# Setup, last slots and first recurrent step reordered; x turned raw; W_ih's halves kept in DRAM; one more wait on GpSimd

### Which function is being tuned?

```python
x = x + attention(x, cond)      # rms-norm of x, modulated by cond; 16 heads; o + o @ W_out
x = x + grid_sample(x, cond)    # two taps, at columns that cond gives
x = x + GRU(h0=cond, inputs=x)  # gi = x @ W_ih + b_ih, gh = h @ W_hh + b_hh, 64 steps
x = x + rk4_scan(q0=cond, p0=cond, drive=x)  # i_couple = tanh(q) @ coupling.T, 4 stages a step
```

```python
y = xf * rsqrt(mean(xf * xf, -1) + EPS)
xn = y * g_norm * (1.0 + scale) + shift      # scale, shift = split(cond @ W_emb + b_emb)
qkv = xn @ W_qkv
```

### Which lines change?

- x is transposed as it is (four transposes a pair instead of eight, since its normalised copy is not transposed any more). A fifth transpose spreads the rows' roots 1/rms along the free axis; ScalarE copies them out of PSUM (`keep_rs`), VectorE multiplies the turned x by them (`scale_x`), GpSimd does the multiplication and addition of the modulation (it did the addition alone; for the first pair VectorE does both).
- W_ih is loaded, scaled and split in slots 16 to 27, one piece a slot like W_hh, and the halves are stored to a DRAM buffer. Six transfers bring them back in the last slot, once W_qkv is no longer used.
- Setup: the small vectors are loaded as rows by ScalarE's queue and turned by one transpose instead of being laid along the partitions by GpSimd's queue. Two pieces of W_qkv and W_out's low half go from VectorE to GpSimd. The order of VectorE, ScalarE and TensorE up to slot 3 is new, and the work for the taps and the seeds goes into later slots.
- The last slot and the drain are written out: samples, mixes and projections in another order, `cell_from_condition` in three parts, the banks psA and psB swapped for the recurrence, other room for the last pair's sampling matrices.
- The first RK4 stage of step 0 is done ahead, between the GRU's first gate products and those of the second step.
- GpSimd's `drift` (W = Q - Z) waits for VectorE's E1 too.

The core of the diff:

```diff
-    yt = [front[:, 2 + u, :] for u in range(2)]
+    rsB = sb("rsB", [PART, PART])
+    split = [front[:, 2 + u, :].bitcast(F16).rearrange("p (i n) -> p i n", i=2) for u in range(2)]
...
+    def wr_source(k):
+        W, k = (W_hh, k) if k < 3 * KC else (W_ih, k - 3 * KC)
+        return W[k // 3 * PART:(k // 3 + 1) * PART, k % 3 * D:(k % 3 + 1) * D]
+
+    def wr_piece(k, i):
+        return Whh[:, i, k // 3, k % 3 * D:(k % 3 + 1) * D] if k < 3 * KC else split[k % 2][:, i, :]
...
+        def store_wih(k):
+            sp.wait_ge(wr_lo, k + 1)
+            n = k - 3 * KC
+            sp.dma_start(wih_dram[n // 3 * PART:(n // 3 + 1) * PART, :, n % 3 * D:(n % 3 + 1) * D], split[k % 2][:, :, :])\
+                .then_inc(wih_out[k % 2], 16)
...
         def load_wih(g):
+            sp.wait_ge(qkv_done, (NP - 1) * 3 + g + 1)
             if g == 0:
-                sp.wait_ge(whh_lo, WHH_PIECES)
-            elif g == 1:
-                sp.wait_ge(xy_T, NP)
-            else:
-                sp.wait_ge(xn_ready, NP)
-                sp.wait_ge(ssq_done, NP * 2)
-                sp.wait_ge(qkv_done, (NP - 1) * 3)
-            for c in range(KC):
-                sp.dma_start(wih32[g][c], W_ih[c * PART:(c + 1) * PART, g * D:(g + 1) * D]).then_inc(wih_in[g], 16)
+                for u in range(2):
+                    sp.wait_ge(wih_out[u], 3 * KC // 2 * 16)
+            for i in range(2):
+                sp.dma_start(Wih[:, i, :, g * D:(g + 1) * D],
+                             wih_dram[:, i, g * D:(g + 1) * D].rearrange("(c p) n -> p c n", p=PART)).then_inc(S_["wih_in"], 16)
 
         def slot(pair, i):
             if p := pair(3):
                 load_x(p)
...
-        with nc.allow_non_contiguous_dma("small vectors, laid along the partitions"):
-            pool.dma_start(bemb[:, :], b_emb.rearrange("(c p) -> p c", p=PART)).then_inc(small_in, 16)
-            pool.dma_start(gnorm[:, :], g_norm.rearrange("(c p) -> p c", p=PART)).then_inc(small_in, 16)
...
+        def low_wv(k):
+            pool.wait_ge(wv_hi, k - 2 * KC + 1)
+            nc.gpsimd.tensor_tensor(wq_piece(k, 1), wq32_piece(k), wq_piece(k, 0), ALU.subtract).then_inc(wv_ready, 1)
...
+        def modulate(p):
+            pool.wait_ge(xr_done, p.n + 1)
+            for mod, op, done in ((modA, ALU.mult, xa_done), (modB, ALU.add, xb_done)):
+                nc.gpsimd.tensor_tensor(xa[:, :, :, :], xa[:, :, :, :],
+                                        mod[:, :, bass.ds(p.n * 2, 2)].unsqueeze(3).broadcast_to([PART, KC, 2, T]), op).then_inc(done, 1)
+                if mod is modA:
...
+        for vector, n in ((b_emb, 2 * KC), (g_norm, KC), (b_ih, 3 * KC), (b_hh, 3 * KC), (bias, KC)):
+            act.dma_start(vrows[at:at + n, :], vector.rearrange("(c p) -> c p", p=PART)).then_inc(rows_of_v_in, 16)
...
+        def high_wr(k):
+            act.wait_ge(wr_in[k % 4], 16 * (k // 4 + 1))
+            wr_free(act, k)
+            a(wr_piece(k, 0), stage[k % 4], scale=WS).then_inc(wr_hi, 1)
...
+        def keep_rs(p):
+            act.wait_ge(xy_T, p.n + 1)
+            need(act, xr_done, p.n)
+            a(rsB[:, :], rsT).then_inc(rs_kept, 1)
+
         def keep_xT(p):
-            act.wait_ge(xy_T, p.n + 1)
+            act.wait_ge(xr_done, p.n + 1)
             for b in range(2):
...
         def scale_x(p):
-            dve.wait_ge(rs_step, (p.n + 1) * STEPS)
-            dve.wait_ge(x_in[p.u], p.half * 16 + 16)
-            need(dve, xy_T, p.n - 1)
-            v.tensor_scalar(yt[p.u][:, :], xtok[p.u][:, :], rs[:, X], WS, ALU.mult, ALU.mult).then_inc(y_done, 1)
+            dve.wait_ge(rs_kept, p.n + 1)
+            need(dve, xn_ready, p.n)
+            v.tensor_tensor(xa[:, :, :, :].rearrange("p c b t -> p c (b t)"), xT.rearrange("p c b t -> p c (b t)"),
+                            rsB[:, :].unsqueeze(1).broadcast_to([PART, KC, PART]), ALU.mult).then_inc(xr_done, 1)
...
+        for i in range(NP - 1):
+            slot(*pairs_at(i))
+
+        build(N3, 0, (0, 1))
+        low_qk(N1, 0)
+        low_qk(N1, 1)
+        build(N3, 0, (2, 3))
+        sums_qk(N0, 0)
+        least(N1)
+        subtract_least(N1)
+        sums_qk(N0, 1)
+        means(QK, N0, None)
+        low_p(N2, 0)
+        newton(NP + 1, QK)
+        low_p(N2, 1)
+        scale_qk(N0)
+        low_o(N2)
+        sum_p(N1)
+        invert_sum(N1)
         low_qk(N0, 0)
         low_qk(N0, 1)
-        build(N2, 1, range(KC))
+        build(N3, 1, range(KC))
+        residual(N2)
+        low_v(N0)
         least(N0)
         subtract_least(N0)
         low_p(N1, 0)
         low_p(N1, 1)
         sum_p(N0)
         invert_sum(N0)
+        weigh_taps(N3, 0)
         low_o(N1)
-        weigh_taps(N2, 0)
-        weigh_taps(N2, 1)
-        build(N1, 0, range(KC))
-        residual(N1)
+        build(N2, 0, range(KC))
+        weigh_taps(N3, 1)
         low_p(N0, 0)
         low_p(N0, 1)
+        residual(N1)
+        build(N2, 1, range(KC))
+        low_o(N0)
+        weigh_taps(N2, 0)
+        build(N1, 0, range(KC))
+        residual(N0)
+        weigh_taps(N2, 1)
         build(N1, 1, range(KC))
-        low_o(N0)
-        for c in range(2, KC):
-            low_wih(0, c)
-        low_wih(2, 0)
-        low_wih(2, 1)
-        residual(N0)
-        low_wih(2, 2)
-        low_wih(2, 3)
+        build(N0, 0, range(KC))
         weigh_taps(N1, 0)
-        build(N0, 0, range(KC))
+        build(N0, 1, range(KC))
         weigh_taps(N1, 1)
-        build(N0, 1, range(KC))
         weigh_taps(N0, 0)
         weigh_taps(N0, 1)
...
         def turn_x(p):
-            pe.wait_ge(y_done, p.n + 1)
             pe.wait_ge(x_in[p.u], p.half * 16 + 16)
             need(pe, exp_done, p.n - 2)
             need(pe, xT_kept, p.n)
-            need(pe, xa_done, p.n)
-            for n, src in enumerate((xtok[p.u], yt[p.u])):
-                for c in range(KC):
-                    last = nc.tensor.transpose(psB[:, n, c * PART:(c + 1) * PART], src[:, c * PART:(c + 1) * PART], ident[:, :])
-            last.then_inc(xy_T, 1)
+            for c in range(KC):
+                nc.tensor.transpose(psB[:, 0, c * PART:(c + 1) * PART], xtok[p.u][:, c * PART:(c + 1) * PART], ident[:, :])
+            pe.wait_ge(rs_step, (p.n + 1) * 3)
+            nc.tensor.transpose(rsT, rs[:, X].broadcast_to([PART, PART]), ident[:, :]).then_inc(xy_T, 1)
...
+        turn_x(FIRST2[0])
+        for i in range(NP - 1):
+            slot(*pairs_at(i))
+
+        turn_qk(N1)
+        project(N0, 0)
+        scores(N1)
+        project(N0, 1)
+        turn_p(N2)
+        project(N0, 2)
+        mix(N2, 0)
+        mix(N2, 1)
         turn_qk(N0)
+        proj(N2)
         scores(N0)
         turn_p(N1)
-        sample(N2, 0)
-        sample(N2, 1)
+        sample(N3, 0)
+        sample(N3, 1)
         mix(N1, 0)
         mix(N1, 1)
+        pe.wait_ge(sub_done, short(N0))
+        for n in range(2):
+            mm(psB[:, n, :], Cp[:, 0, 0, 0:PART], Cp[:, 0, 0, :], start=True, stop=True).then_inc(S_["marked"], 1)
+        turn_p(N0)
         proj(N1)
-        turn_p(N0)
+        sample(N2, 0)
         mix(N0, 0)
         mix(N0, 1)
-        for n in range(2):
-            mm(psA[:, n, :], Cp[:, 0, 0, 0:PART], Cp[:, 0, 0, :], start=True, stop=True).then_inc(S_["marked"], 1)
+        sample(N2, 1)
         proj(N0)
+        cell_from_condition(0)
         sample(N1, 0)
         sample(N1, 1)
-        cell_from_condition()
+        cell_from_condition(1)
+        cell_from_condition(2)
         sample(N0, 0)
         sample(N0, 1)
-
...
             gate_products(Wih, xs, 1, range(GC // 2, 2 * KC)).then_inc(S["rz_done"], 1)
             gate_products(Wih, xs, 1, range(2 * KC, GC)).then_inc(S["gi_done"], 1)
+            stage(Pair(0, 0, 0), 0)
             gi_front(1)
             gi_back(1)
             gh_front(1)
             gh_back(1)
 
         def step(t):
-            stage(t, 0)
+            if t.n:
+                stage(t, 0)
             if has(t, 2):
                 gi_front(t.n + 2)
...
         def first():
+            a(Qs[0][:, :, :], condT[:, :, :]).then_inc(S["Q_done"], 1)
+            tanhs(Pair(0, 0, 0), 0)
             high_xs(0)
-            a(Qs[0][:, :, :], condT[:, :, :]).then_inc(S["Q_done"], 1)
-            high_xs(1)
+            square(Pair(0, 0, 0), 0)
             of_p(0)
             sigmoids(0)
             seed_rz(1)
+            high_xs(1)
             tanh_n(0)
             seed_n(1)
...
+            low_t(Pair(0, 0, 0), 0)
+            cubic(Pair(0, 0, 0), 0, Qs[0])
...
         def drift(n, u):
             pool.wait_ge(S["Q_done"], n + 1)
             pool.wait_ge(S["Z_done"], n + 1)
+            pool.wait_ge(S["E1_done"], n + 1)
             tt(W, Qs[u], Zp).then_inc(S["W_done"], 1)
```

(214 more changed lines are left out.)

340 lines of the change are left out of this document (168 added, 172 removed).

### Where does the old version spend its time?

One profiled execution on the slowest core, in us unless ns is written; L12 is line 12 of the kernel. 1 busy time (PEld: TensorE's weight loads), 2 busy tenths in 40 slices (PEclk: granted clock), 3 DMA queues, 4 the chain that ended last, 5 costly groups with the idle time before them and its releaser, 6 DMA issues.

```text
span 1612.0 us, 96146 instructions
## 1 busy us (share of the span) xinstructions
PE 1536.9 (95%) x42490; PEld 1368.9 (85%) x42490; DVE 1394.7 (87%) x3345; ACT 936.8 (58%) x2877; POOL 673.7 (42%) x829
## 2 busy tenths in 40 slices
PE   5799999999999998799999999999999999999995
PEld 4477777777777776699999999999999999999995
DVE  7788888888888888669899999999999999899997
ACT  5466667766666666255555555555555555555553
POOL 3244444444445544434344344334434433434432
PEclk9899999999999999899999999999999999999998
DMA  6112112111111122000000000000000000000001
GB/s 213 32 58 55 56 57 61 48 42 45 42 48 42 45 61 85 22 5 13 15 14 15 14 13 14 15 14 15 15 14 13 13 15 14 15 13 13 15 15 16
DMA packets 100578, 53.59 MB, mean 33 GB/s; under 512 B 77472, under 2 KB 85792, under 8 KB 100160
## 3 DMA queue, kind: packets, MB, share of 16 engines
q1 hardware_dynamic: 99712, 47.41, 11.8%
q0 software_dynamic: 448, 0.02, 0.1%
HBM read 30.56 MB, written 8.45 MB: 24 GB/s over the span
## 4 chain that ended last, share of the span: by engine, by line
PE 88%; DVE 6%; issue 3%; POOL 1%; ACT 1%; DMA 0%; POOLq 0%; DVEq 0%; ACTq 0%
PE psA L1239 34%; PE psB L1266 14%; PE psQ L984 12%; PE psB L1271 7%; PE psQ L1026 7%; PE psO L1054 5%; PE psO L1042 2%; PE psA L993 2%; PE psB L1008 2%; DVE room L659 1%; PE psA L966 1%; PE psB L1066 1%; DVE first L641 1%; DVE front L750 1%; DVE first L644 1%
## 5 line engine op out<-in xcount | busy, mean ns | idle before, releaser
L1239 PE MATMUL psA<-first,Wx 128*128 128x64 f16 x9216 | 295.5, 194 | 9.5 <-ACT psA L1303 3.9
L1266 PE MATMUL psB<-ts,Cp 128*128 128x64 f16 x8192 | 284.0, 194 | 11.7 <-ACT ts L1303 10.8
L1239 PEld LDWEIGHTS psA<-first,Wx 128*128 128x128 f16 x9216 | 281.7, 99 | 11.3 <-issue 7.1
L1239 PE MATMUL psA<-first,Whh 128*128 128x64 f16 x9072 | 286.6, 193 | 0.8
L1239 PEld LDWEIGHTS psA<-first,Whh 128*128 128x128 f16 x9072 | 273.8, 98 | 1.7 <-issue 1.6
L1266 PEld LDWEIGHTS psB<-ts,Cp 128*128 128x128 f16 x8192 | 258.5, 98 | 13.6 <-ACT ts L1303 11.7
L984 PE MATMUL psQ<-Wx,front 128*128 128x512 f16 x1152 | 267.9, 383 | 0.2 <-POOL front L389 0.2
L1303 ACT ACTIVATE ts<-qst 128x256 f16<-128x256 f32 x192 | 80.1, 417 | 311.9 <-DVE qst L1403 311.9
L984 PEld LDWEIGHTS psQ<-Wx,front 128*128 128x128 f16 x1152 | 111.0, 99 | 119.3 <-issue 4.5
L1536 POOL TENSOR_TENSOR en<-rz,dn 128x256 f32<-128x256 f32 x64 | 46.7, 730 | 289.5 <-issue 285.7
L1271 PE MATMUL psB<-ts,Cp 128*128 128x64 f16 x4096 | 163.4, 194 | 0.5
(11 more groups left out here) (188 smaller groups left out, 3037.2 us busy)
## 6 DMA issues: line engine op xcount, KB each, us to landing
front<-in_x SPq DMA_DIRECT2D x32, 256.0 KB, 2.6
rows<-rows_dram SPq DMA_DIRECT2D x64, 128.0 KB, 3.0
out<-ot SPq DMA_DIRECT2D x512, 16.0 KB, 1.8
x<-x SPq DMA_DIRECT2D x31, 224.0 KB
Whh<-in_L_cond_W_qkv SPq DMA_DIRECT2D x12, 256.0 KB, 11.5
room<-in_L_cond_W_hh SPq DMA_DIRECT2D x12, 256.0 KB, 3.1
front<-in_L_cond_W_ih SPq DMA_DIRECT2D x8, 256.0 KB, 4.2
Cp<-in_L_cond_W_emb SPq DMA_DIRECT2D x2, 512.0 KB, 4.7
```

Source lines behind the costliest of these rows:

```text
L1239: last = mm(o, W_[:, i, c, g * PART:(g + 1) * PART], src[:, j, c, :], start=False, stop=False, skip_group_check=True)
L1266: mm(psF[:, s % 2, m, :], Cp[:, i, c, m * PART:(m + 1) * PART], ts_[:, 0, c, :], start=(c == 0 and m == 0 and i == 0), stop=False, skip_gr ...
```

### How fast was the old version?

| | us |
|---|---|
| median of 3 runs (range) | 1611.16 (1605.98 to 1613.14) |
| the profiled execution, its own time | 1613.75 |
| its span in the trace | 1612.0 |
| TensorE matmuls busy | 1536.9 (95%) |
| VectorE busy | 1394.7 (87%) |
| ScalarE busy | 936.8 (58%) |
| GpSimd busy | 673.7 (42%) |
| TensorE busy, 0 to 80 us | 54.4 of 80 |
| TensorE busy, 400 to 600 us (slots) | 198.99 of 200 |
| TensorE busy, 630 to 700 us (end of the slots to the first step) | 49.9 of 70 |
| TensorE busy, 1000 to 1200 us (recurrence) | 199.62 of 200 |
| granted TensorE clock, whole span | 0.985 |

### Faster or slower?

Change in run time: -0.22%.

| | before | after |
|---|---|---|
| median of 20 runs (range), us | 1612.1 (1605.98 to 1619.95) | 1608.5 (1603.8 to 1612.09) |
| ratio after / before | | 0.9978, 95% interval 0.9968 to 0.9989 |
| span in the trace, us | 1612.0 | 1606.9 |
| TensorE matmuls busy, us | 1536.9 | 1525.0 |
| VectorE busy, us | 1394.7 | 1361.6 |

A forecast was written before the change was run, and what follows sets the result against it. TensorE was taken to bound the slots and the recurrence, waiting mostly for VectorE in setup and drain. Setup 7, slots 7, drain 8 and first step 2 sum to 24 us: 1611 - 24 = 1587 us, 1571 to 1604 in 8 of 10 cases.

The forecast's parts named there:

- TensorE bounds the slots: Slots: TensorE sets their length, so five transposes for eight save 0.39 us a slot, 12 us in 31, counted as 7.
- W_ih's twelve pieces fit into VectorE's idle time: Slots: VectorE has idle time enough for the twelve added pieces of W_ih; no cost of their own was counted.
- The roots' way through ScalarE: Slots: roots pass ScalarE before VectorE scales, ahead of scores VectorE releases barely in time; so 7 us counted of 12.
- Setup: Before the slots: small vectors land sooner (7.63 us wait), two W_qkv pieces leave VectorE, tap work moves behind slot 1; 7 us gained.
- Drain and first step: Drain: VectorE loses eight W_ih pieces, ScalarE twelve, other pairs' products fill gaps, 8 us; first step: one RK4 stage moves in, 2 us.
- GpSimd's wait for E1: Recurrence: it makes W later, but in a stage where TensorE has no idle time to give back; 0 us.
- feared delay of 0.6 us a step: Recurrence: late W makes VectorE delay each tanh, TensorE waits in 64 steps, 38 us, ending at 1625 us; slower overall 0.04.

### Why was the prediction wrong?

Forecast were 1587 us (1571 to 1604) and a gain of 24 us; measured were 1608.5 us and 3.6 us. The direction was right, the size was not. Main cause: what the change takes from TensorE in the slots is off the path that sets the slot. From the last sample of one slot to the scores of the next, VectorE's work is longer than TensorE's, and the change puts another twelve pieces (the low halves of W_ih, 0.68 us each) on just that path. With three unread transposes added to each pair's turn, so that TensorE had eight again, the kernel took 1608.9 us and its slots 19.22 us as before; with VectorE's weight piece moved into the time in which VectorE waits for TensorE's samples, it took 1602.2 us and its slots 18.88 us.

- **"TensorE bounds the slots": this step failed, 7 us forecast from the shorter turns, 3.6 us lost in the slots.** The prediction sized the transposes nearly rightly (0.39 us a slot; three fewer are 0.33 us) and counted 7 of 12 us as gained, because TensorE was busy. Its 199.62 of 200 us are those of the recurrence; the slots from 400 to 600 us had 198.99. But those are slots without a weight piece, where TensorE did set the length. In the twelve slots with a W_hh piece TensorE waited 0.2 us for VectorE each time already; they lasted 19.22 us before and last 19.22 us after.
- **"W_ih's twelve pieces fit into VectorE's idle time": this step failed.** VectorE was idle 17% of the time (400 to 600 us), but a piece stood right behind the last weighing, where VectorE has hardly any idle time before the scores. The slots of the second half, which had no piece, went from 18.94 to 19.22 us. Moving the piece to the wait between two weighings gave 8.2 us back over the slots (490.4 for 498.6 us).
- **The roots' way through ScalarE: right to fear, and most of the saving goes there and to VectorE's work behind it.** In a slot without a piece, eight transposes took 18.94 us before; five would take 18.94 - 0.33 = 18.61 us if TensorE set the slot (an estimate), and the kernel with the piece moved shows 18.88 us, as does slot 29 of the changed kernel, which follows no piece. So 0.06 of the 0.33 us is left. In such a slot VectorE waits 0.17 us for ScalarE's copy of the roots, and then the scores wait 0.20 us for VectorE. With the piece moved and the three transposes put back, the slots last 19.21 us and the kernel 1605.2 us, and VectorE's wait for the copy is 0.50 us.
- **Setup: 7 us forecast, 0.4 us left at slot 5.** The wait of 7.6 us for the small vectors is gone, and slot 2 starts 11 us sooner. Slots 2 and 3 give it back: 20.9 and 27.1 us for 17.7 and 20.3. Missed was that work moved behind slot 1 comes due there. VectorE's work on the grid, moved from slot 0 to slot 2, holds up slot 3's scores, with its way of 5.7 us to DRAM and back behind it: TensorE waits 5.1 us there, where it waited 1.2. In slot 2 the first mix waits 2.9 us for the low half of the coupling's last piece, moved there from slot 1. With the grid put into slot 1, slot 3 fell to 21.6 us and slot 2 rose to 28.0, and the kernel took 1610.9 us. What a cure would be is open; putting the grid back into slot 0, or the coupling's piece into slot 1, was not tried.
- **Drain and first step: 10 us forecast, 6.6 us measured.** From the start of slot 31 to the third step's gate product it took 102.4 us before and 95.9 us after. What was forecast is in the trace: VectorE's busy time in this stretch fell by 6.4 us and ScalarE's by 11.5, and TensorE's listed waits fell from 19.9 to 14.9 us. The size was too large, since others hold TensorE now: 3.6 us for GpSimd's normalised softmax, 3.1 us for the low half of the mix, 2.5 us for sampling matrices, and 3.8 us before the first W_ih products. No run took the drain apart, so which part of the change brought the 6.6 us is open.
- **GpSimd's wait for E1: 0 forecast, 0 measured.** Without it the changed kernel took 1606.5 us (ratio to before 0.9972, interval 0.9958 to 0.9986, against 0.9978 with it); the kernel before with it alone had a ratio of 1.0005 (0.9991 to 1.0019). The feared delay of 0.6 us a step did not come either: from 720 to 1560 us no wait of TensorE is listed in the changed kernel.
- **The sum by stretches** in the two profiled executions: 0.4 (setup) - 3.6 (slots) + 6.6 (drain, first steps) = 3.4 us, and the recurrence and end add 1.7 us (3.4 us less in 61 steps, 1.7 us more at the end). The runs' 3.6 us are near the first sum; the steps' difference is no effect of the change that a run could show, as eight profiled executions spread over 10 us in these steps (861.1 to 871.5).

### What carries over to other kernels?

A busy share of 98 or 99% on one engine does not say that its work is the limit: ask which path releases the instruction at which it waits even a little, and walk that path instruction by instruction before counting a saving. Idle time of an in-order engine can be filled only where it stands. A piece of 0.7 us took the place of a wait between two weighings and cost 0.34 us a slot more right behind the second; before work is moved, ask what the engine would have done next and who waits for that.

### What did the runs show of the hardware?

- **VectorE's operations on SBUF grow long beside GpSimd's, and the profile books it as busy time.** E1 (an operation of VectorE in each step of the recurrence, two SBUF inputs of 128x256 f32) takes 1.00 us beside GpSimd's W and 0.43 us when W waits for it, in both kernels, by that wait alone. A 64x512 operation took 0.68 us alone and 2.27 us beside GpSimd's 2.22 us. The Trainium skill's page "SBUF — State Buffer", section "Who interferes with whom", says that VectorE and GpSimd share one pair of ports as an exclusive lock, which a VectorE instruction with two SBUF inputs meets when GpSimd reads SBUF; the trace of E1 agrees. The wait lowered VectorE's busy time by some 0.57 us a step and the time by nothing that the runs can tell.
- **f32 transposes follow one another much faster than one lasts.** Each 128x128 transpose is shown with 0.27 us, but the slots grew by 0.33 us for three, 0.11 us each. The Trainium skill's page "TensorE: Matmul & The Clock Gate", section "Part 4: PE-mode transpose", gives about 275 ns for one in a kernel's context, beside a measurement in bf16; the duration shown here for f32 is near it. A sum has to go by the spacing.
- **The 14.00 us step is a floor that is often missed.** About half of the 61 steps (34 before, 35 after) last 14.00 us or a little less and the others up to 14.9 us; the sum of the excess was between 7 and 18 us in eight profiled executions, and no trace shows what sets it.
